# Regrouping the sums of an attention step into three blocks over two steps, with single instead of double maxima

**Profile.** How to read it: one execution, slowest core, us unless ns; L and a number is a source line. 1 busy time by engine, 2 the same in 40 slices (tenths; PEclk the granted TensorE clock), 3 DMA queues, 4 the chain that set the end, 5 groups by cost and what they waited for, 6 DMA issues and landing times. The chain is left out here.

```text
span 4415.2 us, 80670 instructions
## 1 busy us (share of the span) xinstructions
PE 4093.8 (93%) x33368; PEld 1994.7 (45%) x33368; DVE 3362.0 (76%) x3912; ACT 2941.2 (67%) x5460; POOL 244.9 (6%) x192
## 2 busy tenths in 40 slices
PE   5899999879999897999988999879999997999998
PEld 3333333433333473333346678733333343333347
DVE  5899999489999457999943224479999947999954
ACT  2488888538888633888852323328888862888864
POOL 2000000100000111000010000020000012000012
PEclk9899999989999998999998989989999998999999
DMA  5200000130000013000000010040000004000000
GB/s 191 78 13 13 13 9 9 46 109 17 13 13 13 24 37 102 14 13 16 10 12 30 1 41 1 11 144 10 13 13 13 10 20 136 13 14 16 13 20 25
DMA packets 79388, 144.38 MB, mean 33 GB/s; under 512 B 15629, under 2 KB 33614, under 8 KB 76715
## 3 DMA queue, kind: packets, MB, share of 16 engines
q1 hardware_dynamic: 71144, 119.66, 8.7%
q10 hardware_dynamic: 7878, 19.57, 1.6%
HBM read 94.90 MB, written 44.27 MB: 32 GB/s over the span
## 5 line engine op out<-in xcount | busy, mean ns | idle before, releaser
L934 DVE TENSOR_REDUCE at_mpart<-at_mxp 128x2 f32<-128x1024 f32 x2176 | 2645.2, 1224 | 164.1 <-PE at_mxp L784 139.3
L902 ACT ACTIVATE at_probs<-at_scores 128x512 f32<-128x512 f32 (+1 forms) x4377 | 2375.4, 596 | 351.9 <-PE at_scores L809 263.9
L784 PE MATMUL at_mxp<-kst,qst 62*128 62x512 f32 x4352 | 1548.9, 456 | 97.4 <-PEq L474 61.2
L809 PE MATMUL at_scores<-qst,kst 64*128 64x512 f32 (+1 forms) x4377 | 1631.4, 452 | 1.0 <-ACT at_probs L902 1.0
L823 PE MATMUL at_acc<-at_probs,at_vst 128*32 128x256 f32 (+1 forms) x18176 | 1455.6, 392 | 36.6 <-ACT attn L879 22.6
L809 PEld LDWEIGHTS at_scores<-qst,kst 64*128 64x128 f32 (+1 forms) x4377 | 660.8, 184 | 885.3 <-ACT at_probs L902 824.0
L823 PEld LDWEIGHTS at_acc<-at_probs,at_vst 128*32 128x32 f32 (+1 forms) x18176 | 360.7, 108 | 833.2 <-ACT at_probs L902 420.5
L784 PEld LDWEIGHTS at_mxp<-kst,qst 62*128 62x128 f32 x4352 | 618.1, 188 | 164.3 <-issue 87.5
L1077 DVE RECIPROCAL op_rd<-op_po 128x16 f32<-128x16 f32 x80 | 18.6, 233 | 232.8 <-PE op_po L1030 232.6
L1771 DVE TENSOR_TENSOR ex_hid_low<-ctxT,ex_hid_high 128x512 fp32r<-128x512 f32 x56 | 38.7, 691 | 140.5 <-ACT ex_hid_high L1706 140.5
L388 POOL TENSOR_SCALAR nm_xn<-x_sb,x_mean_var,nm_rstd 128x256 f32<-128x256 f32 x32 | 41.9, 1318 | 1801.6 <-DVE nm_rstd L369 1801.6
(11 more groups left out here) (233 smaller groups left out, 3885.3 us busy)
## 6 DMA issues: line engine op xcount, KB each, us to landing
q_parts<-pj_parts SPq DMA_DIRECT2D x40, 512.0 KB, 3.6
qst<-q_parts SPq DMA_DIRECT2D x300, 64.0 KB
k_parts<-pj_parts SPq DMA_DIRECT2D x34, 512.0 KB, 3.4
qst<-q_parts SPq DMA_DIRECT2D x300, 32.0 KB
kst<-k_parts ACTq DMA_DIRECT2D x12, 400.2 KB
kst<-k_parts SPq DMA_DIRECT2D x12, 400.2 KB
kst<-k_parts ACTq DMA_DIRECT2D x8, 512.0 KB
kst<-k_parts SPq DMA_DIRECT2D x8, 512.0 KB
```

The costliest lines, as they stand in the source:

```text
L784: last = pe.matmul(mxp[:, n % 2, e, 0:width], qst[rows, u % QRING, i, qt * P:(qt + 1) * P], kst[rows, g, i, key:key + width], start=True, ...
L809: return pe.matmul(score_bank(h)[0:r, :], kst[rows, U % NG, j // 2, s * P:s * P + r], qst[rows, U % QRING, j // 2, :], start=True, stop=True)
L902: nc.scalar.activation(probs[0:r, G % 2, order[h], :], score_bank(h)[0:r, :], ACT.Exp, scale=1.0 / DH ** 0.5).then_inc(s_p.sem, 1)
L934: nc.vector.reduce_max(mpart[:, u % 2, :, i * QT + qt, part], mxp[:, n % 2, :, 0:whole[part][1]], AX).then_inc(s_mt.sem, 1)
```

**Old kernel.**

- time, median of 3: 4416.07 us
- profiled execution: its own time, span: 4417.04 us, 4415.2 us
- busy PE, DVE, ACT: 4093.8 us (93%), 3362.0 us (76%), 2941.2 us (67%)
- granted TensorE clock, mean: 0.964
- double maxima on DVE (L934): 2176, 2645.2 us busy, mean 1224 ns
- exponentials on ACT (L902): 4377 + 167 (four a step: 1136 steps), mean 596 and 594 ns
- scores in the stretch 300 to 500 us: 319 (79.75 steps in 200 us)
- DVE copy of 128x512 from PSUM (L379), DVE sum of 128x1024 from PSUM (L1729): 683 ns, 1217 ns

**Computes.**

```python
def _attn(q, k, v):                      # float32
    scores = jnp.einsum('bqhd,bkhd->bhqk', q, k) * scale
    w = jax.nn.softmax(scores, axis=-1)
    out = jnp.einsum('bhqk,bkhd->bqhd', w, v)
```

**Change tried.**

`max_pairs` becomes `max_stream`: a piece of 512 columns for one row half takes the place of a pair of two, with 4 banks in rotation. Up to the first exponential, VectorE still reduces two pieces in one instruction (`step`), afterwards one. In the steps, a piece follows every score. In the units before the last, an even step has its sums in two halves, after the second and the fourth score; an odd step has them whole, after the third. In the last unit they are whole, at the end of the step. The lead before the first exponential is 18 pieces where it was 10 pairs.

```diff
 LOADS = HALVES * 4
-LEAD = 10
-TURN_LEAD = 5
+LEAD = 18
+TURN_LEAD = 8
 TURN_STEPS = 3
...
-def max_pairs(nk):
+def max_stream(nk):
...
             for qt in range(QT):
-                out += [("part", u, i, qt, k) for k in range(len(whole))]
+                out += [("part", u, i, qt, k, e) for k in range(len(whole)) for e in range(HALVES)]
                 if rest and qt == 1:
-                    out.append(("rest", u, i, 0, len(whole)))
+                    out += [("rest", u, i, 0, len(whole), e) for e in range(HALVES)]
     return out, len(out) // NU
...
     items = HG * QT
-    stream, PER_UNIT = max_pairs(nk)
+    stream, PER_UNIT = max_stream(nk)
     FIRST = PER_UNIT + LEAD
-    assert PER_UNIT == 2 * KT
+    assert PER_UNIT == HG * KT
     turn_step = [(u - 1) * KT + KT - TURN_STEPS for u in range(NU)]
+    def turn_head(G):
+        return 2 + G % 2
+
     def turn_turn(u):
-        return u + (HG * turn_step[u] + HALVES if u else 0)
+        return u + (HG * turn_step[u] + turn_head(turn_step[u]) if u else 0)
     def score_turn(h):
-        return h + 1 + sum(HG * turn_step[u] + HALVES <= h for u in range(1, NU))
+        return h + 1 + sum(HG * turn_step[u] + turn_head(turn_step[u]) <= h for u in range(1, NU))
...
         acc = ctx.enter_context(nc.psum_tensor(f"at{m.uid}_acc", [P, CH], F32))
-        mxp = ctx.enter_context(nc.psum_tensor(f"at{m.uid}_mxp", [P, 2, HALVES, CH], F32))
+        mxp = ctx.enter_context(nc.psum_tensor(f"at{m.uid}_mxp", [P, 4, CH], F32))
         LAST = (NU - 1) * HG * KT
...
                 return scores[:, score_turn(h) % 3, :]
-            return mxp[:, (h - LAST) % 7 // 2, (h - LAST) % 7 % 2, :] if (h - LAST) % 7 < 4 else scores[:, (h - LAST) % 7 - 4, :]
+            return mxp[:, (h - LAST) % 7, :] if (h - LAST) % 7 < 4 else scores[:, (h - LAST) % 7 - 4, :]
...
         def _(pe):
-            def take_pair(n):
-
-                what, u, i, qt, part = stream[n]
+            def take_piece(n):
+
+                what, u, i, qt, part, e = stream[n]
                 g = u % NG
-                pe.wait_ge(s_mt.sem, s_mt.at(n - 1))
+                rows = slice(HALF_ROWS * e, HALF_ROWS * e + MAX_ROW)
+                pe.wait_ge(s_mt.sem, s_mt.at(n - 3))
                 if n == u * PER_UNIT:
...
                     pe.wait_ge(s_k[g // 2].sem, s_k[g // 2].at(16 * LOADS))
-                for t in range(1 if what == "part" else QT):
-                    for e in range(HALVES):
-                        rows = slice(HALF_ROWS * e, HALF_ROWS * e + MAX_ROW)
-                        if what == "part":
-                            key, width = whole[part]
-                            last = pe.matmul(mxp[:, n % 2, e, 0:width], qst[rows, u % QRING, i, qt * P:(qt + 1) * P],
-                                             kst[rows, g, i, key:key + width], start=True, stop=True)
-                        else:
-                            last = pe.matmul(mxp[:, n % 2, e, t * rest:(t + 1) * rest],
-                                             qst[rows, u % QRING, i, t * P:(t + 1) * P],
-                                             kst[rows, g, i, rest_key:nk], start=True, stop=True)
+                if what == "part":
+                    key, width = whole[part]
+                    last = pe.matmul(mxp[:, n % 4, 0:width], qst[rows, u % QRING, i, qt * P:(qt + 1) * P],
+                                     kst[rows, g, i, key:key + width], start=True, stop=True)
+                else:
+                    for t in range(QT):
+                        last = pe.matmul(mxp[:, n % 4, t * rest:(t + 1) * rest],
+                                         qst[rows, u % QRING, i, t * P:(t + 1) * P],
+                                         kst[rows, g, i, rest_key:nk], start=True, stop=True)
                 last.then_inc(s_mx.sem, 1)
...
-            def weigh(G, half):
+            def weigh(G, q0, q1):
...
                 r = tile_rows(nk, s)
-                queries = slice(half * CH // 2, (half + 1) * CH // 2)
-                if half == 0:
+                queries = slice(q0, q1)
+                if q0 == 0:
                     pe.wait_ge(s_p.sem, s_p.at(score_turn(HG * G + HG - 1) + 1))
...
                     last = pe.matmul(acc[32 * j:32 * j + 2 * DH, queries], vst[0:r, s, g * HG + j, :],
-                                     probs[0:r, G % 2, j, queries], start=(s == 0 and half == 0),
-                                     stop=(s == KT - 1 and half == 1))
-                if half == 1:
+                                     probs[0:r, G % 2, j, queries], start=(s == 0 and q0 == 0),
+                                     stop=(s == KT - 1 and q1 == CH))
+                if q1 == CH:
                     last.then_inc(s_av.sem, 1)
...
                     turn(0)
-                take_pair(n)
-                if n % 2 == 1 and t < KT:
+                take_piece(n)
+                if n % 3 == 2 and t < KT:
                     project_v(t)
...
                     pe.wait_ge(s_mi.sem, s_mi.at(32 * (U + 1)))
-                for j in (1, 0, 3, 2):
+                ahead = U < NU - 1
+                for k, j in enumerate((1, 0, 3, 2)):
                     score(U, s, j, h).then_inc(s_st.sem, 1)
...
                     h += 1
-                    if j % HALVES and n < len(stream):
-                        take_pair(n)
+                    if n < len(stream):
+                        take_piece(n)
                         n += 1
-                    if G and j == 0:
-                        weigh(G - 1, 0)
-                    if j == 0 and G in turn_step[1:]:
+                    if ahead and G and G % 2 == 0 and k == 1:
+                        weigh(G - 1, 0, CH // 2)
+                    if ahead and G % 2 and k == 2:
+                        weigh(G - 1, 0, CH)
+                    if G in turn_step[1:] and k == turn_head(G) - 1:
                         turn(turn_step.index(G))
-                if G:
-                    weigh(G - 1, 1)
-            for half in range(2):
-                weigh(NU * KT - 1, half)
+                if ahead and G and G % 2 == 0:
+                    weigh(G - 1, CH // 2, CH)
+                if not ahead:
+                    weigh(G - 1, 0, CH)
+            weigh(NU * KT - 1, 0, CH)
...
                 for h in range(HG * G, HG * G + HG):
-                    if h == HG * G + HALVES and G in turn_step[1:]:
+                    if h == HG * G + turn_head(G) and G in turn_step[1:]:
                         save_max(turn_step.index(G))
...
-            for n in range(len(stream)):
-                what, u, i, qt, part = stream[n]
-                if n == u * PER_UNIT:
+            n = 0
+            while n < len(stream):
+                what, u, i, qt, part, e = stream[n]
+                step = HALVES if n < FIRST else 1
+                first = n - u * PER_UNIT
+                if first == 0:
                     dve.wait_ge(s_nm.sem, s_nm.at(u - 1))
-                dve.wait_ge(s_mx.sem, s_mx.at(n + 1))
+                dve.wait_ge(s_mx.sem, s_mx.at(n + step))
                 if what == "part":
-                    nc.vector.reduce_max(mpart[:, u % 2, :, i * QT + qt, part], mxp[:, n % 2, :, 0:whole[part][1]],
-                                         AX).then_inc(s_mt.sem, 1)
+                    nc.vector.reduce_max(mpart[:, u % 2, e:e + step, i * QT + qt, part],
+                                         mxp[:, n % 4:n % 4 + step, 0:whole[part][1]], AX).then_inc(s_mt.sem, step)
                 else:
-                    nc.vector.reduce_max(mpart[:, u % 2, :, i * QT:(i + 1) * QT, part],
-                                         mxp[:, n % 2, :, 0:QT * rest].rearrange("p e (t n) -> p e t n", n=rest),
-                                         AX).then_inc(s_mt.sem, 1)
-                if u and n - u * PER_UNIT < 3:
-                    (max_of_pieces, high_part, low_part)[n - u * PER_UNIT](u - 1)
+                    nc.vector.reduce_max(mpart[:, u % 2, e:e + step, i * QT:(i + 1) * QT, part],
+                                         mxp[:, n % 4:n % 4 + step, 0:QT * rest].rearrange(
+                                             "p e (t n) -> p e t n", n=rest), AX).then_inc(s_mt.sem, step)
+                n += step
+                if u and first == 0:
+                    max_of_pieces(u - 1)
+                if u and first == 2:
+                    high_part(u - 1)
+                if u and first == (4 if step > 1 else 3):
+                    low_part(u - 1)
+
             max_of_pieces(NU - 1)
...
```

**Effect.** The edit hardly moved the run time (-0.49%).

The changed kernel takes 4393.13 us (median of 5 runs, 4389.62 to 4397.07) against 4416.07 us: a ratio of 0.9951, with a 95% interval of 0.9936 to 0.9965. It is about 23 us faster, where 100 us were forecast.

A forecast was written before the change was run, and what follows sets the result against it. TensorE's block changes bound the steps before, VectorE after: 2.42 us a step against 2.51 saves 95 us, shorter leads 5 us, so 4416 - 100 = 4316 us. Range 4250 to 4400 us, chance of faster 0.83.

The forecast's parts named there:

- the lead: Before each attention's first exponential: a shorter lead saves one double maximum per phase, 5 us in five.
- the steady part: Steps of the five attention phases: 2.42 us a step against 2.51, saving 95 us over 1,065 steps that carry maxima.
- TensorE's own blocks: Attention steps: three score and three sum blocks over two steps, 4.58 us instead of 4.92, or 2.29 a step.
- The limit of the steady part: Attention steps after the change: VectorE is the limit, four single maxima costing 2.40 us a step.
- coupling: Attention steps: three engines between 2.25 and 2.40 us and only three score banks, so about 2.42 us a step.
- A single maximum: VectorE in the attention steps: half the elements save about 0.53 us, so a single maximum costs 0.60 us.
- The milder rival of the prediction: Attention steps: the exponentials' three banks stall TensorE at each long block, no gain left; chance of within 0.2%: 0.05.
- ScalarE's four exponentials: Attention steps: ScalarE needs 2.25 us a step for its four exponentials.
- The strongest way to the other side: Attention steps: single maxima do not overlap, 0.69 us each, 2.76 a step, near 4680 us; chance of slower 0.12.

**Why the prediction was right about the direction and wrong about the size.**

The forecast was 4316 us; the kernel takes 4393.13 us. The direction was right and the time lies in the range of 4250 to 4400 us, but the gain is 23 us of the 100 expected. Two terms missed by nearly the same amount, the lead by 49 us and the steady part by 47 us. A gain of 19 us in the last units that was not in the sum hid part of this. That the time lies in the range is luck to that extent, for 19 us more would have been 4412 us.

**The main cause of the missing gain is the lead, the stretch before an attention's first exponential.** The prediction gave it one term, one double maximum less in each attention, 5 us saved in all. It measured 270.6 us against 226.6 us over the five attentions, 44 us lost. The step that failed is that the lead was taken to be unchanged but for its count of maxima. The diff turns the condition for projecting the values from every second pair (every fourth single piece) to every third piece, and the prediction has no term for that line. Every other projection now stands between the two pieces that one double maximum needs, so that VectorE idles for 1.01 us and three pairs with two projections take 4.50 us instead of 3.4. While projections run, a double maximum came every 1.67 us on average, where it was every 1.17 us before. With that one condition set back to every fourth piece, and nothing else, the kernel took 4346.3 us (ratio to the kernel before 0.9844, interval 0.9828 to 0.9861) and its leads 221.9 us: 47 us faster than the change as it was made, with the 5 us of the prediction in it. With a projection behind every whole pair, and so none in the middle of one but twice as dense as before the change, it took 4381.38 us. TensorE then needs 1.49 us for a pair and its projection and is the limit itself; whole pairs alone were not enough.

The clock is the smaller part of it. The five leads spent 141 us at 1.2 GHz instead of 59, and most of this costs nothing. Behind the projections a double maximum starts every 1.13 us at either clock, and with a projection behind every pair, where TensorE is at 1.2 GHz for 119 us behind the projections, a double maximum takes 1.12 us there on average. Where the lower clock meets projections, one takes 2.0 us instead of 1.06, which comes to some 10 of the 49 us that the term missed. This is an estimate, from how much leads with the same number of keys differ in one run.

On the clock, the Trainium skill says in "TensorE: Matmul & The Clock Gate", section "What's actually happening", that "the default state is throttled, and activity releases the throttle". The traces agree: in the first lead of the changed kernel the granted clock was 1.00 in a window of 10 us with TensorE busy for 8.55 us, 0.69 in the next with 6.89 us and 0.50 in the one after with 6.83 us, and it was back at 1.00 once scores and sums kept TensorE busy for over 9 us.

**TensorE's own blocks were costed well.** Score blocks were put at 0.20 us for opening and 0.23 us for each matrix per row half, and a whole sum at 1.0 us, 4.58 us for two steps. The trace has 0.67, 0.90 and 0.57 us, and 1.00 us for the whole sum, 4.61 us with the wait left out. With all sums in halves and single maxima kept, units over 2048 keys went back from 39.4 to 40.4 us: the grouping is what makes the steady part faster.

**The limit of the steady part was misjudged.** The prediction named VectorE, at 2.40 us a step, and added 0.02 us for coupling. A single maximum did cost what was derived: one starts 0.598 us after the last, by the median of the trace, against 0.60. But with the maxima of 2048 keys cut to half their width a unit still took 39.45 us, as before that cut. What holds the steady part is a chain: the fourth score of an odd step is issued only behind the whole sums, and the next half of the sums needs its exponential. TensorE has the work of 0.90 us to do between the two, but the sums start 1.18 us after the score's issue, so it waits 0.28 us in two steps. ScalarE's load is not the reason, as it idles until that score comes. With only that exponential halved, the kernel took 4324.09 us (one run) and units fell from 39.4 to 38.5 us and from 32.5 to 31.4 us. At 4.78 us for two steps they are then at the pace that the prediction had derived for VectorE. The 14 middle units of each attention saved 43 us, and the first units 5 us, where 95 us were forecast for both together. The milder rival of the prediction, that TensorE would stall at each long block with nothing left of the gain, had the kind of stall right, at one block in three and for half of the gain.

**The last unit was left out of the sum.** Whole sums there, with no maxima to find, cut it from 35.5 to 31.2 us over 2048 keys and from 28.7 to 25.1 us over 1601 keys, 19 us in all. With halves put back there alone the kernel took 4419.53 us (one run) and its last units their old time, 157.1 against 157.0 us. The prediction had read ScalarE's four exponentials as 2.25 us and so as no slower than TensorE; in the new last unit, where ScalarE never idles, exponentials follow one another every 0.49 us on average, 1.95 us for four. The 2.25 us were a pace set by the scores, not ScalarE's own.

**The strongest way to the other side did not happen.** It was that single maxima would not overlap and would cost their full 0.69 us each. They do overlap: they last 0.68 us and start 0.60 us apart. The Trainium skill says in "VectorE: DVE Perf Modes", section "The DRAIN you can't avoid", that the next operation waits until the pipe is empty, and adds that one which is not held starts earlier; this trace shows the second, with 0.08 us between the next start and the end of the one before.

The sum as it was measured: +44 in the leads, -5 and -43 in the units ahead of the last, -19 in the last, so -23 us.

**What to carry to other kernels.**

When an index changes its unit (here from pairs to single pieces), go through every condition on it, those outside the steady loop too: one modulus cost 47 of the 70 us that this change can gain. Side work that is slipped between paired producers belongs behind the pair, and so thinly spread that pair and side work fit into the consumer's pace (here every second pair did, every pair did not). Time at the lower TensorE clock is a loss only where TensorE sets the pace: read the pace at both clocks before blaming the clock. To find the limit of a balanced loop, look for the block that takes longer than an equal one beside it (1.18 against 0.90 us here) rather than for the engine with the most busy time, and take a pace as an engine's own only where its instructions follow one another without a wait.

**What the runs showed of the hardware that was not expected.**

- Exponentials of 128x512 last 0.60 us each, but start closer than that when scores lie ready: 0.48 to 0.51 us apart in the last unit of the changed kernel, with a mean of 0.488 and a median of 0.478 us. In its steady part the median is 0.494 us.
- In the changed kernel VectorE's maxima fill 199.6 us of 200 and are still not the limit. At half the width they fill 119.5 us, and the units take as long.
- The lead's length is not the same for the same code. In kernels whose lead is that of the change, the five sum to 268.2, 269.0, 270.6, 273.9 and 274.8 us, and the time at the lower clock in them to 124.9, 129.1, 140.9, 151.0 and 151.9 us, in the same order. What differs is how much of it meets projections: 42.3, 47.7, 55.4, 65.8 and 70.0 us, against 81 to 86 us behind them in all five. A projection takes 2.0 us at the lower clock and 1.06 us at the full one. With the projections behind every fourth piece both are smaller, 221.9 and 54.6 us. With one behind every second piece the time at the lower clock is 145.1 us, but 119 us of it lie behind the projections, and the leads take 254.3 us.
